# Last mixture-of-experts layer: every expert on every token, or tokens sorted by expert into blocks

**Profiler page.** The page is one execution under the profiler, slowest core; times in us unless marked ns, Lnnn a source line. Parts: engine busy times, 40 slices in busy tenths (PEclk is TensorE's granted clock), DMA queues, the critical chain, the costliest instruction groups (busy, mean ns, idle before and its releaser), DMA issues.

```text
span 840.8 us, 12789 instructions
## 1 busy us (share of the span) xinstructions
PE 752.8 (90%) x4220; PEld 508.7 (61%) x4220; DVE 459.2 (55%) x1237; ACT 384.0 (46%) x1078; POOL 283.9 (34%) x473
## 2 busy tenths in 40 slices
PE   6887899888897789999998999999996887899997
PEld 3553344354465677778876798989894373344443
DVE  3764888866535687778873344344433322433444
ACT  3544344445433366765554444444544334244332
POOL 0000233300001688888882567575770000000000
PEclk9999999987879999999999999999999897799999
DMA  9800112000000000000000000000004000110100
GB/s 395 365 1 1 51 50 76 25 1 1 1 1 1 1 2 1 2 2 1 2 1 2 1 2 1 2 1 2 1 1 200 1 1 0 51 46 30 50 26 25
DMA packets 6545, 29.93 MB, mean 36 GB/s; under 512 B 952, under 2 KB 3008, under 8 KB 5584
## 3 DMA queue, kind: packets, MB, share of 16 engines
q1 hardware_dynamic: 6480, 29.12, 9.0%
HBM read 28.53 MB, written 0.59 MB: 35 GB/s over the span
## 4 chain that ended last, share of the span: by engine, by line
PE 73%; DVE 11%; POOL 7%; ACT 5%; issue 4%; DMA 1%; SPq 0%; DVEq 0%; POOLq 0%; ACTq 0%
PE ps L659 66%; PE ps L762 3%; PE ps L976 3%; POOL arena L2164 3%; POOL arena L2179 2%; DVE arena L1387 1%; DVE small L1374 1%; POOL ln L2179 1%; ACT ln L1862 1%; ACT ln L1863 1%; POOL arena L2168 1%; DVE arena L1380 1%; DMA z<-in_x 1%; ACT arena L1969 1%; DVE y L1326 0%
## 5 line engine op out<-in xcount | busy, mean ns | idle before, releaser
L659 PE MATMUL ps<-y,shared_w 128*128 128x512 f32 x276 | 137.2, 617 | 1.9 <-DVE arena L1437 1.3
L2179 POOL TENSOR_SCALAR arena<-arena,small 128x128 f32<-128x128 f32 (+1 forms) x160 | 92.3, 588 | 60.3 <-DVE small L1616 57.8
L659 PE MATMUL ps<-arena 128*128 128x128 f32 (+5 forms) x596 | 82.5, 402 | 18.9 <-DVE arena L1380 13.9
L659 PEld LDWEIGHTS ps<-y,shared_w 128*128 128x128 f32 x276 | 54.2, 199 | 71.5 <-issue 68.3
L659 PE MATMUL ps<-arena,shared_w 128*32 128x4 f32 (+1 forms) x392 | 87.7, 355 | 6.7 <-DVE arena L1481 2.6
L659 PE MATMUL ps<-arena,w_1f 128*128 128x128 f32 (+3 forms) x416 | 91.3, 354 | 1.3 <-ACT arena L2003 1.0
L659 PEld LDWEIGHTS ps<-arena 128*128 128x128 f32 (+3 forms) x596 | 56.8, 180 | 39.5 <-DVE arena L1380 18.1
L1827 DVE TENSOR_TENSOR arena<-arena 128x512 f32<-128x512 f32 x64 | 44.1, 692 | 66.2 <-PE ps L659 60.3
L2113 ACT ACTIVATE arena<-ps,bias 128x512 f32<-128x512 f32 x64 | 43.8, 687 | 71.4 <-PE ps L659 70.2
L2140 POOL TENSOR_TENSOR arena<-arena 128x512 f32<-128x512 f32 x18 | 28.8, 1600 | 136.8 <-DVE arena L1465 136.8
L659 PEld LDWEIGHTS ps<-arena,w_1f 128*128 128x128 f32 (+1 forms) x416 | 64.3, 190 | 17.4 <-issue 12.1
(11 more groups left out here) (270 smaller groups left out, 1452.2 us busy)
## 6 DMA issues: line engine op xcount, KB each, us to landing
arena<-expert_weights SPq DMA_DIRECT2D x16, 512.0 KB, 3.6
w_1f<-in_L1f SPq DMA_DIRECT2D x1, 7168.0 KB, 29.4
shared_w<-in_L SPq DMA_DIRECT2D x2, 2048.0 KB, 10.1
shared_w<-in_L SPq DMA_DIRECT2D x1, 2884.0 KB, 13.3
const<-in_const SPq DMA_DIRECT2D x1, 1294.0 KB
null_sel<-in_null_sel SPq DMA_DIRECT2D x1, 1024.0 KB, 31.5
w_h<-in_hash SPq DMA_DIRECT2D x1, 1024.0 KB, 34.5
w<-in_L SPq DMA_DIRECT2D x1, 708.0 KB, 32.6
```

The source lines that it names most:

```text
L659: return nc.tensor.matmul(o, l, r, start=start, stop=stop, skip_group_check=True)
L2179: P.tensor_scalar(p[:, c0:c0 + m], p[:, c0:c0 + m], r, None, ALU.mult).then_inc(f1["nrm"], 1)
```

**Starting point.**

- runs (median): 843.73 us
- profiled execution, its own time: 842.64 us
- its span: 840.8 us
- busy: PE, VectorE (DVE), ScalarE (ACT), GpSimd (POOL): 90%, 55%, 46%, 34%
- the chain that ended last: PE 73%, DVE 11%, POOL 7%, ACT 5%
- mean granted TensorE clock: 0.949

**Computes.**

```python
def _L3_ffn_ref(x, w_router, w1, b1, w2, b2):   # 8 experts, hidden 512, top 2
    xf = x.reshape(-1, 128)
    probs = jax.nn.softmax(xf @ w_router, axis=-1)
    topk_w, topk_idx = jax.lax.top_k(probs, 2)
    mask = jax.nn.one_hot(topk_idx, 8, dtype=xf.dtype)
    weights = jnp.sum(topk_w[..., None] * mask, axis=1)
    h = jax.nn.gelu(jnp.einsum('te,ieh->tih', xf, w1) + b1)
    out = jnp.einsum('tih,ihe->tie', h, w2) + b2
    return jnp.sum(out * weights[..., None], axis=1).reshape(x.shape)
x = x + _L3_ffn_ref(_layernorm(x), ...)
```

**Change tried.** The tokens' two experts are found on the chip, and each token gets two places, sorted by expert; an expert's places are filled up to whole blocks of 128, 23 blocks in all whatever the routing. Token rows and two buffers are kept in memory. Per block the rows are fetched by index (GpSimd), turned, sent through one expert's up, GELU and down, and stored by index. The block's weights and biases (128 x 1028) come by a transfer whose address is read from SBUF. At the end both results of each token are read back, weighted and added. The load of all expert weights into SBUF and the expert rows of this layer go away. The diff, cut:

```diff
+NB = (2 * T + E * 127) // 128
+NT = F3 // 128
+LW = 2 * F3 + NT
+SPARE = 2 * T
+ROWS_AHEAD, UP_RING, WEIGHTS_RING, OUT_RING = 6, 3, 4, 4
+POOL_HOT = 10
...
-            sp.wait_ge(s_x, x_ready(min(4, stop)))
-            sp.wait_ge(loaded["L0"], 16)
-            sp.wait_ge(loaded["L0x"], 16)
-            for k in range(2):
-                sp.dma_start(shared_w[:, k * 4096:(k + 1) * 4096],
-                             dram["L3"][:, k * 4096:(k + 1) * 4096]).then_inc(loaded["L3"], 16)
-            if stop > 7:
-                expert_rows(1, m3["hw"], 2 * F3 // 128, 0)
+                        sp.wait_ge(m0["hw"], 2 + 2 * (e - 1))
...
+            for b in range(B):
+                sp.wait_ge(r3["act"], ACT3["y_tok"] + b)
+                for c in range(2):
+                    sp.dma_start(by_tiles(token_rows[c * T + b * S:c * T + (b + 1) * S, :]),
+                                 half(y_tok, b).rearrange("p (t d) -> p t d", d=D)).then_inc(r3["rows"], 16)
+                if b == 0:
+                    sp.dma_start(by_tiles(token_rows[SPARE:, :]),
+                                 half(y_tok, b).rearrange("p (t d) -> p t d", d=D)).then_inc(r3["rows"], 16)
+            sp.wait_ge(r3["dve"], DVE3["experts"])
+            for j in range(NB):
+                if j >= WEIGHTS_RING:
+                    sp.wait_ge(m3["dn"], j - WEIGHTS_RING + 1)
+                at = sp.value_load(expert_at[0:1, j:j + 1], min_val=0, max_val=(E - 1) * LW)
+                sp.dma_start(staged[j % WEIGHTS_RING], dram["L3"][:, bass.ds(at, LW)])\
+                    .then_inc(staged_done[j % WEIGHTS_RING], 16)
+            for k in range(OUT_RING):
+                sp.wait_ge(store_done[k], 16 * len(range(k, NB, OUT_RING)))
+            for b in range(B):
+                for c in range(2):
+                    sp.dma_start(half(results[c], b).rearrange("p (t d) -> p t d", d=D),
+                                 by_tiles(place_rows[c * T + b * S:c * T + (b + 1) * S, :])).then_inc(result_done[b], 16)
...
-                gate(1, W2("router"), LN_OF[7])
...
-                    mm(ps[:, b, :], W3("w2")[:, c:c + 128], hw[k % 3], start=False,
-                       stop=(e == E - 1 and f == NT - 1)).then_inc(m3["dn"], 1)
...
+                gate(r3["pe"], W2("router"), LN_OF[7])
+                for bank, src in ((4, y), (2, xT)):
+                    for b in range(B):
+                        for t in range(4):
+                            t0 = b * S + t * 128
+                            last = nc.tensor.transpose(ps[:, bank + b, t * 128:(t + 1) * 128], src[:, t0:t0 + 128], ident)
+                        last.then_inc(r3["pe"], 1)
+                pe.wait_ge(r3["dve"], DVE3["sel"])
+                mm(ps[:, 6, 0:8 * E], C("before"), sel_et, stop=False)
+                pe.wait_ge(r3["dve"], DVE3["upto"])
+                mm(ps[:, 6, 0:8 * E], ones_c[:, :], upto, start=False)
+                mm(ps[:, 6, 8 * E:9 * E], ones_c[:, :], upto.rearrange("p (e t) -> p e t", t=8)[:, :, 7]).then_inc(r3["pe"], 1)
+                pe.wait_ge(r3["dve"], DVE3["weights"])
+                gate_turn(r3["pe"], cw3, 0)
+                pe.wait_ge(r3["act"], ACT3["weights"])
+                for t in range(8):
+                    last = mm(ps[:, 2 + t // 4, t % 4 * 128:(t % 4 + 1) * 128], cw3T[0:E, t * 128:(t + 1) * 128],
+                              rows[:, 128:256])
+                last.then_inc(r3["pe"], 1)
+                pe.wait_ge(r3["dve"], DVE3["coded"])
+                for n in range(16):
+                    if n < POOL_HOT:
+                        if n % 5 == 0:
+                            pe.wait_ge(r3["dve"], DVE3["hot"] + n // 5)
+                    else:
+                        pe.wait_ge(r3["hotp"], 1)
+                    last = mm(ps[:, 6, 128:128 + NB], hot[:, n, :], coded[:, n, :], start=(n == 0), stop=(n == 15))
+                last.then_inc(r3["pe"], 1)
+                def turn(j):
+                    pe.wait_ge(fetch_done[j % ROWS_AHEAD], 16 * (j // ROWS_AHEAD + 1))
+                    if j >= 2:
+                        pe.wait_ge(m3["tc"], j - 1)
+                    nc.tensor.transpose(ps[:, 4 + j % 2, 0:128], fetched[j % ROWS_AHEAD], ident).then_inc(m3["tp"], 1)
+                def up(j):
+                    pe.wait_ge(m3["tc"], j + 1)
+                    pe.wait_ge(staged_done[j % WEIGHTS_RING], 16 * (j // WEIGHTS_RING + 1))
+                    if j == 2:
+                        pe.wait_ge(r3["dve"], DVE3["base"])
+                    if j >= UP_RING:
+                        pe.wait_ge(m3["gelu"], NT * (j - UP_RING + 1))
+                    for f in range(NT):
+                        last = mm(ps[:, j % UP_RING, f * 128:(f + 1) * 128],
+                                  staged[j % WEIGHTS_RING][:, f * 128:(f + 1) * 128], places_y[j % UP_RING])
+                    last.then_inc(m3["up"], 1)
+                def down(j):
+                    if j >= 2:
+                        pe.wait_ge(m3["ev"], j - 1)
+                    for f in range(NT):
+                        pe.wait_ge(m3["gelu"], NT * j + f + 1)
+                        last = mm(ps[:, 6 + j % 2, 0:D], hidden[j % UP_RING][:, f * 128:(f + 1) * 128],
+                                  staged[j % WEIGHTS_RING][:, F3 + f * 128:F3 + (f + 1) * 128],
+                                  start=(f == 0), stop=(f == NT - 1))
+                    last.then_inc(m3["dn"], 1)
+                turn(0)
+                turn(1)
+                up(0)
+                for j in range(NB):
+                    if j + 2 < NB:
+                        turn(j + 2)
+                    if j + 1 < NB:
+                        up(j + 1)
+                    down(j)
...
+                dve.wait_ge(r3["pe"], PE3["logits"])
+                link(V.tensor_reduce(top3, e3(ps[:, 7, 0:8 * E]), AX.X, ALU.max))
+                link(V.tensor_tensor(e3(z8), e3(ps[:, 7, 0:8 * E]), over_e(top3), ALU.subtract))
+                link(first_of(0, z8))
+                link(V.scalar_tensor_tensor(z3b, sel[0], FAR, z8, ALU.mult, ALU.add))
+                V.tensor_reduce(top, e3(z3b), AX.X, ALU.max).then_inc(r3["dve"], 1)
+                dve.wait_ge(r3["dve"], DVE3["z"])
+                link(V.tensor_tensor(e3(z3b), e3(z3b), over_e(top), ALU.subtract))
+                link(first_of(1, z3b))
+                V.tensor_tensor(sel_et.rearrange("p (e t) -> p t e", t=8), e3(sel[0]), e3(sel[1]), ALU.add)\
+                    .then_inc(r3["dve"], 1)
+                dve.wait_ge(r3["dve"], DVE3["sel"])
+                V.tensor_tensor_scan(upto, C("tiles"), sel_et, 0.0, ALU.mult, ALU.add).then_inc(r3["dve"], 1)
...
+                dve.wait_ge(r3["pe"], PE3["places"])
+                tot = ps[:, 6, 8 * E:9 * E].unsqueeze(2).to_broadcast([128, E, 8])
+                link(V.tensor_tensor(e3(over), tot, C("edges").unsqueeze(1).to_broadcast([128, E, 8]), ALU.is_gt))
+                link(V.tensor_reduce(nblocks, e3(over), AX.X, ALU.add))
+                link(V.tensor_tensor_scan(ended, nblocks, nblocks, 0.0, ALU.add, ALU.max))
+                link(V.scalar_tensor_tensor(first, ended, 1.0 / 128, nblocks, ALU.add, ALU.subtract))
+                link(V.scalar_tensor_tensor(e3(place_et), first.unsqueeze(2).to_broadcast([128, E, 8]), 128.0,
+                                            e3(ps[:, 6, 0:8 * E]), ALU.mult, ALU.add))
...
+                nb = [128, 16, NB]
+                link(V.tensor_tensor(in_block, C("blocks").unsqueeze(1).to_broadcast(nb),
+                                     block_no.unsqueeze(2).to_broadcast(nb), ALU.is_equal))
+                V.tensor_tensor(coded, in_block, C("code").unsqueeze(2).to_broadcast(nb), ALU.mult).then_inc(r3["dve"], 1)
+                dve.wait_ge(r3["dve"], DVE3["within"])
+                for n in range(0, POOL_HOT, 5):
+                    V.tensor_tensor(hot[:, n:n + 5, :], C("iota").unsqueeze(1).to_broadcast([128, 5, 128]),
+                                    within[:, n:n + 5].unsqueeze(2).to_broadcast([128, 5, 128]), ALU.is_equal)\
+                        .then_inc(r3["dve"], 1)
...
+                dve.wait_ge(r3["pe"], PE3["codes"])
+                link(V.scalar_tensor_tensor(no_code, ps[:, 6, 128:128 + NB], 0.5, C("spare"), ALU.is_lt, ALU.mult))
+                V.scalar_tensor_tensor(index[:, :], no_code, -1.0, ps[:, 6, 128:128 + NB], ALU.add, ALU.add)\
+                    .then_inc(r3["dve"], 1)
+                def turned(j):
+                    dve.wait_ge(m3["tp"], j + 1)
+                    if j >= UP_RING:
+                        dve.wait_ge(m3["up"], j - UP_RING + 1)
+                    V.tensor_copy(places_y[j % UP_RING], ps[:, 4 + j % 2, 0:128]).then_inc(m3["tc"], 1)
...
+                    dve.wait_ge(result_done[b], 32)
+                    for c in range(2):
+                        dst = (base, y)[c]
+                        for t in range(4 * b, 4 * b + 4):
+                            r = slice(t * 128, (t + 1) * 128)
```

(220 more changed lines are left out.)

43 lines of the change are left out of this document (20 added, 23 removed).

**Forecast.** TensorE's matmuls were taken to bound the last layer. Indices near 727, loop 731 to 795, end near 808, 32 us under 840.8; less 4 us for waits, 28 us come off 843.7: about 815 us, range 798 to 843.

**After the run.** New time over old: 0.965, so faster.

The changed kernel takes 812.1 us (median of 4 runs, 810.63 to 817.15), the kernel before 842.79 us (median of 4, the three runs above and one more): a ratio of 0.965, 95% interval 0.9608 to 0.9692, about 31 us less. The profiled execution took 810.74 us with a span of 808.9 us.

What follows compares the result with a forecast made beforehand.

Steps and rivals of the forecast that it cites:

- The sort: Before the loop: more dependent steps than the old gate that ended at 723.35 us, so indices near 727 us.
- the way back: After the loop: last indexed store 3.6 us, reading back 4.3 us, sums and output 5.5 us, ending near 808 us.
- the loop: Last layer's 23 blocks: 2.8 us a block, 64 us in all, running from 731 to 795 us.
- The total: Whole kernel: 28 us off 843.7 us, about 815 us, range 798 to 843; chance of faster 0.86.
- the price of a 128x128 matmul: TensorE in each block: 0.286 us a matmul, so eight and a transpose cost about 2.6 us.
- The turn: Transpose in each block on TensorE: counted as the ninth matmul at 0.286 us, within about 2.6 us a block.
- Weights just hidden behind a ring of four: In the loop: a block's 526 KB take about 2.6 us at the 2048 KB transfer's rate, just hidden.
- The rival: In the loop: GpSimd over 2.1 us per indexed transfer makes it slower; at 2.4 us about 858 us; slower 0.10.
- The first fetch and turn: Between indices and loop: first fetch, turn and copy add 4 us, from 727 to 731 us.
- the reserve of 4 us: Whole kernel: 4 us added for waits that can't be seen, cutting the gain from 32 to 28 us.

**Why the prediction was right.**

**The main cause.** Every expert on every token is 8 x 1024 = 8192 token rows; 23 blocks of 128 are 2944. TensorE's 111.97 us of matmuls became a loop over these blocks that takes 59.1 us in all, 52.9 us less. The sort of the tokens and the first fetch of rows give back 15.6 us (26.6 us from the router to the first block against 11.0 us before) and the way back 9.4 us (14.9 against 5.5 us): 27.9 us net. In the profiled executions the last layer also began 4.0 us earlier; see below. That the number of blocks is what pays was shown by doing the work of 24 blocks a second time: 62.9 us more in the loop, 873.17 us in all, against 839.15 us for the kernel before on the same chip.

**The total, 815 us against 812.1 us, was right, but the loop was right for the wrong reason.** I forecast 2.8 us a block, bounded by TensorE at 2.6 us. Measured are 2.59 us, but TensorE's own pace is 1.90 us: with eight places for block weights in SBUF instead of four, and with plain stores by SyncE in place of the indexed stores by GpSimd, the loop fell from 59.1 to 45.5 us, TensorE without a gap. With half of the matmuls left out and nothing else changed it fell by 4.2 us only, to 54.9 us. The step that was mis-sized is the price of a 128x128 matmul. I took 0.286 us from a stretch of mixed small matmuls (49 records of 64 columns and 21 of 128); back to back in this loop, eight of them take 1.79 us, 0.224 us each. The turn (the transpose of a block's fetched rows) takes 0.11 us, and I had charged it as a matmul.

**What held the loop instead** are two limits of almost the same pace. GpSimd needs 0.97 or 0.99 us to issue an indexed transfer and 0.30 us until the next, so 2.57 us for a block's fetch and store, and it worked without a longer gap for 41 us of the loop. A block's weights wait until the down (the second product) of four blocks earlier has freed their place; that down ends 0.1 + 2.0 us after the landing of the next block's weights, and with 0.7 us of SyncE and 4.9 us to landing this makes 7.7 us for three blocks, again 2.57 us each. Neither alone was the cause: eight places for weights left the kernel at 0.9676 of the time before (0.965 with four), and the stores off GpSimd alone left the loop at 62.2 us (59.1 us with them). Both together brought 0.9474 and a loop of 45.5 us. That kernel left out the way back to the tokens' places, so it shows where TensorE's limit is, not a version to use.

**"Weights just hidden behind a ring of four" failed.** I held the weights' transfers to be covered by the work on the blocks ahead, and took 2.6 us a transfer from the rate of a long one. In the loop a transfer landed 4.9 us after its issue, with the DMA engines 83% busy; the first one issued after the loop had begun took 3.6 us. The rate was not what counted but the time from a place coming free to the landing. With 3.6 us, which the profile before has for a transfer of 512 KB too, the same sum would allow 2.1 us a block; at 4.9 us it is the limit. The Trainium skill ("DMA: Bandwidth & Descriptors", Anatomy of one DMA) gives, for transfers issued by GpSimd, a fixed part of about 2 us and the bytes at 436 GB/s; an estimate from it is 2.2 us for the 65,536 bytes of an indexed transfer. The trace agrees where little else was under way: 2.2 us for the last indexed store. In the full loop fetches and stores had a median of 4.5 us.

**The rival, that GpSimd must spend over 2.1 us on each of the 46 indexed transfers and the kernel gets slower, did not come true**: 1.28 us from one to the next. Its mechanism was right, though: transfers leave GpSimd one after the other, and that is one of the two limits.

**The sort was mis-sized by 6.8 us.** I forecast 14.6 us from the router to the indices (712.4 to 727) and measured 21.4 us (708.3 to 729.7). VectorE's small operations took 0.12 to 0.3 us each, about as in the gate before. I had put TensorE's share at nothing: a piece of 48 records, the product with the second biases and then the codes from which the indices come, took 10.74 us of the chain, its last 7.02 us for 16 matmuls of only 23 columns. The granted clock was 0.50 (1.2 GHz) from 718.5 to 729.4 us; in the 2.5 us before, at 0.99, TensorE had been busy for 1.1 us. Part of the loss is this clock: in the profile of the kernel whose only change was plain stores by SyncE the same sort took 17.9 us, with the router's 16 records in 2.11 us instead of 3.59 us (granted clock 0.89 against 0.53) and the second biases, at 1.00, in 2.05 us instead of 3.72 us. The codes took 6.3 us there, for the most part at 0.50; no run has them wholly at 1.00. The first fetch and turn took 5.2 us (forecast 4) and the way back 14.9 us (forecast 13.4). These losses of 9.5 us were covered by a loop 5 us shorter than the forecast 64 us, the reserve of 4 us and the earlier start. That the total came within 3 us is luck: errors of opposite sign that cancelled.

**What to carry to other kernels.**

When a loop of blocks brings its own operands, reckon the pace of each ring as (issue lag + time to landing + work until the place is free) over the number of blocks that share this time, and the issuing engine's time per transfer, beside the arithmetic; a ring that only hides the transfer's rate does not hide its round trip. (A ring is a set of places that are filled in turn. Here a place came free only after the next block's weights had landed, so that three blocks shared the 7.7 us, and not four.) Where two limits lie within a few hundredths of a microsecond, removing one shows almost nothing, and only the run without both tells what each is worth. The price of a small matmul is best read from a stretch of the same shape, since a mixed stretch overstated it here by over a quarter (0.286 against 0.224 us).

**What the runs showed of the hardware that I had not expected.**

The two kernels ran in step up to shortly before the last feed-forward part: the same four records start at 693.85 us before and at 693.89 us after. Then the granted clock was 0.80 from 695 to 700 us and 0.54 from 700 to 705 us before, and 1.00 in both stretches after; the four records took 3.54 us and 2.00 us. From the chain of the kernel before:

```profile
693.85 3.54 PE ps L659 x4
```

By the last layer's router this made 4.0 us (712.36 against 708.32 us). In the five later profiles, with the same work up to there, the router began anywhere from 707.9 to 715.4 us. So a single profile of this kernel moves by several microseconds with where low clock falls, and parts of it, not whole spans, are to be compared.

With more transfers in flight the first one behind them landed later: with eight instead of four block weights issued ahead, the first indexed fetch landed 5.8 us after its issue instead of 2.7 us, and 6.1 us in the kernel that had its stores by SyncE besides.
